# Two layers on eight cores: last weight blocks placed in early key and value memory, a long sum in one bank, rows normalised before the last share is added

## The chip, the cores and the metric

The kernel runs on all eight cores of one Trainium2 chip, each a copy of the same program on its own data. The time is that of the slowest core, in microseconds (us) of the device. Each core has a tensor engine (PE) that multiplies into eight PSUM banks of 128 x 512 float32, a vector engine (DVE), a scalar engine (ACT), GpSimd (POOL) and SyncE (SP), which issues the transfers here.

## What is computed

Inputs are x (2 x 512 x 1024) and a context (2 x 1024 x 1024). Each core owns 128 rows of x. Cut to its steps, the reference is:

```python
x = x + fake_quant(layernorm(x)) @ fake_quant(ctx)
x = x + (h @ W_base.T + b_base) + lora(h, top 2 of 8 experts)          # h = layernorm(x)
q, k, v = h @ Wq.T, ctx @ Wk.T, ctx @ Wv.T      # h = layernorm(x); 32 query heads, 8 key heads, width 128
out = softmax(rms(q) @ rms(k).T / sqrt(128) + mask) @ v
x = x + out @ Wo.T                              # Wo: 1024 x 4096
s = (h @ Wq2.T) @ keys.T                        # h = layernorm(x); 64 experts
gate = softmax over the 16 largest of s
x = x + ((h @ A.T) * gate) @ B.T * 2            # A: 512 x 1024, B: 1024 x 512
```

## The kernel before

**Weights in pieces.** Every large product runs in three passes of float16: each operand is split into a high half and what it leaves, the low half. Weights come in blocks of 128 x 4096 float32 (512 x 1024 of the matrix), each in four pieces of 128 x 1024. SP's `load_w` (L372) brings a piece into a ring of five staging buffers, ACT's `high` (L451, its activation is L456) writes the high half, DVE's `low` (L631, its operation is L633) the low half, and only then may SP load the fifth piece after it. `ITEMS` (L66) lists the blocks with the slot that holds each, `SPLITS` (L70) the pieces in order. Blocks O0 to O7 are the output weights, A and B those of the last layer. `SPLIT_WITH` (L85) says with which attention tile each piece is split; both engines go through it at the tile's end.

**Attention.** The loop over 32 tiles (one head each, `TILES`) stands written out on each engine; four tiles make a group g that shares one key head, i is the tile's place in it. In tile t, PE does the scores of tile t + 3 (`score`, products L1105), eight transposes of the probabilities of tile t (`turn`, L1120), then in tiles 0 and 1 of a group the values of the group before (`weigh`, L1134) and in tiles 2 and 3 the group's share of the output: `share(g - 1, i - 2)` multiplies four heads by block O into `share_bank[n]`, n being the output half (products L987). ACT does the exponential of tile t + 2 (L542), divides (L555), and writes high halves of transposed probabilities (L597) and of values (`value_high`, L550). DVE inverts the sum (L849), every fourth tile divides (L854), writes the values' low half (`value_low`, L859), adds a finished share to the rows in `xa` (`share_add`, L866), adds the mask of tile t + 3 (L841), and writes two low halves of probabilities (L904). Values and second output half share bank 2, so `weigh` waits for the `share_add` of the second half. DVE, ACT and PE each work strictly in the written order; waits go over semaphores.

**The tail.** Behind tile 31 PE weighs the second half of group 7 (`weigh_half`, L1147), multiplies share 7 in two halves of its heads, runs 12 products on a bank of no use (`warm`, L994), and goes on with the last layer: transposes of the normalised rows h (L1001), router product (L1215), key product (L1239), expert product z (L1222), transposes of the gated z (L1246), output product y (L987). ACT splits what was turned (`split_turned`, L475; DVE's part is L683). DVE takes statistics of each half of the rows (`half_stats`, L660), a first guess of the inverse root (L133), normalises with that guess (L931) and makes good its error later in one factor per row, `lack` (L935 to L943), by which the scores are multiplied (L947). Then come the 16 largest (L949 to L958), the gate, and the gated z (L966). B's second piece gets its low half from POOL (L446).

## Time and profile before

| | us |
|---|---|
| median of three runs | 497.45 |
| lowest and highest of them | 430.32, 501.66 |
| the profiled execution | 430.89 |
| its span on the slowest core (core 4) | 429.1 |
| spans of the eight cores | 426.1 to 429.1 |
| PE, DVE, ACT, POOL busy | 417.4, 355.3, 271.6, 3.4 |

Busy time of PE is modelled and takes in the time in which a product drains, so a gap shorter than that doesn't show; the starts of products show it. The times in a timeline are from the first instruction of the span. Attention's tiles lie from about 238 to 399 us, the tail behind them.

### The profile page before, as it was taken

Reading aid. Unit: us, or ns where it says so; the run is one execution under the profiler, and the core shown is the slowest. Engines: PE = TensorE matmul, PEld = TensorE weight load, DVE = VectorE, ACT = ScalarE, POOL = GpSimd, SP = SyncE. Lnnn points to the kernel's source line nnn. Section 1 sums busy time; section 2 is a strip of 40 time slices with the busy share of each in tenths; the row PEclk is TensorE's granted clock in tenths of the full one; section 3 lists DMA queues with packets and bytes.
Section 4 is the critical chain, followed back from the end, with each engine's and each line's share of the span. In section 5 each row is a group of like instructions: output and inputs, shape, how many; then the busy total and the mean of one; then the engine's idle time right before and its main releaser. Section 6 shows DMA issues by size and latency. Waiting matters only on the chain.

```text
span 429.1 us, 6116 instructions; the slowest of 8 cores (426.1 to 429.1 us)
## 1 busy us (share of the span) xinstructions
PE 417.4 (97%) x2186; PEld 217.9 (51%) x2187; DVE 355.3 (83%) x774; ACT 271.6 (63%) x531; POOL 3.4 (1%) x11
## 2 busy tenths in 40 slices
PE   6899999999999999999999999999999999999996
PEld 2344444454455445555445555554555555556564
DVE  2567998891599999799995989999999988997983
ACT  3536866242346654666636868889888888886720
POOL 1000000000000000000000000000000000000100
PEclk9699999999999999999999999999999999999999
DMA  7955999371726666477760341454454334434701
GB/s 160 343 183 125 317 247 274 99 197 70 171 76 176 200 172 175 124 164 196 183 183 7 98 99 37 117 141 127 120 152 135 107 99 113 130 100 124 218 5 49
DMA packets 18350, 62.36 MB, mean 145 GB/s; under 512 B 2320, under 2 KB 2704, under 8 KB 18320
## 3 DMA queue, kind: packets, MB, share of 16 engines
q1 hardware_dynamic: 18320, 61.98, 52.7%
q8 instruction: 17, 0.28, 0.3%
q14 instruction: 13, 0.11, 0.1%
HBM read 61.45 MB, written 0.52 MB: 144 GB/s over the span
## 4 chain that ended last, share of the span: by engine, by line
PE 88%; DVE 7%; DMA 2%; issue 1%; SPq 0%; ACT 0%; DVEq 0%
PE psum L1028 48%; PE psum L987 14%; PE psum L1105 9%; PE psum L1134 7%; PE psum L1120 6%; DMA v_mem<-in_ctx_t 2%; PE psum L1039 2%; PE psum L1147 1%; DVE w_mem L633 1%; DVE c_mem L904 1%; DVE w_mem L841 1%; PE psum L1059 1%; PE psum L1001 1%; DVE k_mem L633 1%; DVE xa L866 0%
## 5 line engine op out<-in xcount | busy, mean ns | idle before, releaser
L1028 PE MATMUL psum<-w_mem,c_mem 128*128 128x512 f16 x768 | 172.8, 384 | 3.7 <-DVE w_mem L814 3.0
L1028 PEld LDWEIGHTS psum<-w_mem,c_mem 128*128 128x128 f16 x768 | 75.4, 99 | 94.2 <-issue 4.0
L633 DVE SCALAR_TENSOR_TENSOR w_mem<-stage,w_mem 128x1024 f16<-128x1024 f32 x86 | 102.6, 1219 | 3.6 <-ACT w_mem L456 3.0
L456 ACT ACTIVATE w_mem<-stage 128x1024 f16<-128x1024 f32 x86 | 88.5, 1068 | 5.0 <-DMA stage<-in_wblk 4.9
L503 ACT ACTIVATE junk<-psum 128x128 bf16<-128x128 f32 x96 | 25.2, 280 | 51.4 <-PE psum L1028 51.4
L597 ACT ACTIVATE c_mem<-psum 128x512 f16<-128x512 f32 x64 | 34.7, 596 | 21.4 <-PE psum L1120 21.4
L1105 PE MATMUL psum<-k_mem,q_mem 128*128 128x512 f16 x192 | 46.7, 379 | 0.4 <-DVE stat L841 0.3
L841 DVE CUSTOM_DVE_ANT_0 w_mem<-psum,maskt 128x1024 f32<-128x1024 f32 x32 | 39.0, 1220 | 7.7 <-PE psum L1105 4.7
L987 PE MATMUL psum<-w_mem,h_mem 128*128 128x512 f16 x192 | 43.9, 379 | 1.5 <-DVE h_mem L859 0.7
L1028 PE MATMUL psum<-w_mem,ht 128*128 128x512 f16 x192 | 42.9, 379 | 0.0
L904 DVE TENSOR_TENSOR c_mem<-psum,c_mem 128x512 f16<-128x512 f32 x64 | 41.1, 683 | 1.0 <-ACT c_mem L597 0.9
L542 ACT ACTIVATE w_mem<-w_mem,stat 128x1024 f32<-128x1024 f32 x32 | 36.9, 1154 | 3.7 <-DVE stat L841 3.7
L1134 PE MATMUL psum<-c_mem,v_mem 128*128 128x512 f16 x168 | 38.5, 379 | 0.0
L494 ACT ACTIVATE v_mem<-psum 128x512 f16<-128x512 f32 x16 | 9.5, 592 | 38.5 <-PE psum L1028 38.5
L1120 PE MATMUL psum<-ident,w_mem 128*128 128x128 f32 x256 | 33.2, 273 | 0.0
L1120 PEld LDWEIGHTS psum<-ident,w_mem 128*128 128x128 f32 x256 | 29.9, 140 | 6.2
L1105 PEld LDWEIGHTS psum<-k_mem,q_mem 128*128 128x128 f16 x192 | 18.6, 98 | 21.7 <-DVE stat L841 0.6
L1028 PEld LDWEIGHTS psum<-w_mem,ht 128*128 128x128 f16 x192 | 18.8, 98 | 21.1
L987 PEld LDWEIGHTS psum<-w_mem,h_mem 128*128 128x128 f16 x192 | 18.6, 98 | 21.4 <-issue 2.4
L555 ACT ACTIVATE w_mem<-w_mem,stat 128x1024 f32<-128x1024 f32 x25 | 28.7, 1149 | 0.0
L704 DVE SCALAR_TENSOR_TENSOR v_mem<-psum,v_mem 128x512 f16<-128x512 f32 x16 | 11.0, 686 | 18.3 <-ACT v_mem L494 18.3
L1134 PEld LDWEIGHTS psum<-c_mem,v_mem 128*128 128x128 f16 x168 | 16.4, 98 | 16.7
(156 smaller groups left out, 384.2 us busy)
## 6 DMA issues: line engine op xcount, KB each, us to landing
stage<-in_wblk SPq DMA_DIRECT2D x94, 512.0 KB, 5.2
k_mem<-in_ctx_kn SPq DMA_DIRECT2D x8, 512.0 KB, 6.7
v_mem<-in_ctx_t SPq DMA_DIRECT2D x6, 512.0 KB, 8.5
v_mem<-in_ctx_t SPq DMA_DIRECT2D x4, 256.0 KB, 7.8
stage<-in_wblk SPq DMA_DIRECT2D x4, 256.0 KB, 8.7
stage<-in_wra SPq DMA_DIRECT2D x1, 544.0 KB, 7.0
xa<-in_x SPq DMA_DIRECT2D x1, 512.0 KB, 9.9
stage<-in_lora_b SPq DMA_DIRECT2D x1, 512.0 KB, 6.0
```

What stands on the lines that cost most here:

```text
L456: nc.scalar.activation(parts(q, 0), staged(q), ACT.Copy, scale=WSC).then_inc(w_hi, 1)
L542: nc.scalar.activation(prob[r], prob[r], ACT.Exp, bias=stat[:, 0, r:r + 1], scale=-1.0, accum_out=stat[:, 1, r:r + 1]).then_inc(exped, 1)
L555: nc.scalar.activation(prob[r], prob[r], ACT.Copy, scale=stat[:, 2, r:r + 1]).then_inc(normed[0], 1)
L597: nc.scalar.activation(pt[g % 2][0][:, 4 * c:4 * c + 4, i * P:(i + 1) * P], turn_bank[c].rearrange("p (k n) -> p k n", k=4), ACT.Copy).the ...
L633: nc.vector.scalar_tensor_tensor(parts(q, 1), staged(q), WSC, parts(q, 0), ALU.mult, ALU.subtract)\
L841: nc.vector.tensor_tensor_reduce(out=prob[r].rearrange("p (n w) -> p n w", n=2), in0=psum[:, score_bank(t):score_bank(t) + 2, :], in1=mask ...
L904: nc.vector.tensor_tensor(part[1], turn_bank[c].rearrange("p (k n) -> p k n", k=4), part[0], ALU.subtract).then_inc(p_lo, 1)
L987: ins = nc.tensor.matmul(dst, left[k][l], right[k][r], start=(first and k == 0 and (l, r) == PASSES[0]), stop=(last and k == n - 1 and (l, ...
L1028: ins = nc.tensor.matmul(bank[u % UNIT_BANKS], left, w[r][:, k, :], start=(k == 0 and (l, r) == PASSES[0]), stop=(k == KC - 1 and (l, r) = ...
L1105: ins = nc.tensor.matmul(bank[score_bank(t) + n], qt[l][:, t, :], kt[r][:, g, n * W512:(n + 1) * W512], start=((l, r) == PASSES[0]), stop= ...
L1120: ins = nc.tensor.transpose(turn_bank[c][:, j * P:(j + 1) * P], prob[t % RING_E][:, k * P:(k + 1) * P], ident[:, :])
L1134: ins = nc.tensor.matmul(value_bank(g), v[l][:, g // HG, k, g % HG * P:(g % HG + 1) * P], pt[g % 2][r][:, k, :], start=(k == 0 and (l, r) ...
```

## The change

- A and B move to other memory. Block A is held by the key memory of groups 0 to 3, free once 16 tiles are scored; B by the value memory of the same groups, free once four groups are weighed (`slot_free`). A's four pieces are split with tiles 19, 23, 27 and 29, each behind an O piece of that tile. B's first two stand at tile 31, the other two in the tail.
- O2's and O3's pieces stand at tiles 10, 11, 11, 12 and 13, 14, 15, 15, in place of 9, 10, 11, 12 and 12, 13, 14, 15.
- The first output half (n = 0, bank 7) is summed in its bank over groups 0 to 6: no `share_add(g, 0)` for g below 6. `ADDED` lists the ones left.
- Statistics are taken of the rows before share 7 is added. The rows' mean after share 7 comes from 12 products of one column (the heads by the mean of O7's weights, whose sums ACT's `accum_out` gives) between the two halves of share 7. Rows are centred and scaled by the root's first guess, taken from those earlier statistics, and the share is added to h from PSUM, times that guess.
- The true variance of h comes from squares summed on ACT; a second inverse root, `gain`, with three steps, stands between and behind the 16 largest, and the exponential takes it as its scale. Share 7 is added to `xa` later, one half ahead of the gate, one ahead of the last output.
- The 12 `warm` products, POOL's operation and its two semaphores go. Banks of the last layer change.

```diff
          ("Q4", W_Q + 4, 2), ("Q5", W_Q + 5, 1), ("Q6", W_Q + 6, 2), ("Q7", W_Q + 7, 2)]
 ITEMS += [(f"O{g}", W_O + g, 2 if g % 2 else 0) for g in range(NG)] + [("A", W_A, 3), ("B", W_B, 4)]
-FIRST, SPLITS = {}, []
+A_WITH = {19: 0, 23: 1, 27: 2, 29: 3}
+A_ITEM = len(ITEMS) - 2
+FIRST, A_PIECES, SPLITS = {}, [], []
 for n, (name, _, _) in enumerate(ITEMS):
     FIRST[name] = len(SPLITS)
-    SPLITS += [(n, c) for c in range(2 if name == "S" else PIECES)]
+    if name != "A":
+        for c in range(2 if name == "S" else PIECES):
+            SPLITS.append((n, c))
+            if name[0] == "O" and HG * int(name[1]) + c in A_WITH:
+                A_PIECES.append(len(SPLITS))
+                SPLITS.append((A_ITEM, A_WITH[HG * int(name[1]) + c]))
...
 SPLIT_WITH = {0: (56, 57)}
+O_WITH = (3, 3, 4, 5, 6, 7, 8, 9, 10, 11, 11, 12, 13, 14, 15, 15)
+FIRST_O = [name for name, _, _ in ITEMS].index("O0")
 for g in range(NG):
     for c in range(PIECES):
-        t = (3, 3, 4, 5)[c] if g == 0 else HG * g + c + max(3 - g, 0)
-        SPLIT_WITH[t] = SPLIT_WITH.get(t, ()) + (FIRST[f"O{g}"] + c,)
+        t = O_WITH[HG * g + c] if g < 4 else HG * g + c
+        SPLIT_WITH[t] = SPLIT_WITH.get(t, ()) + (SPLITS.index((FIRST_O + g, c)),)
+        if t in A_WITH:
+            SPLIT_WITH[t] += (A_PIECES[A_WITH[t]],)
 SPLIT_WITH[NH - 2] += SPLIT_WITH[NH - 1]
-SPLIT_WITH[NH - 1] = (FIRST["A"], FIRST["A"] + 1)
-POOLED = FIRST["B"] + 1
+SPLIT_WITH[NH - 1] = (FIRST["B"], FIRST["B"] + 1)
 TILES = NH
...
-        w_slot += [[k_mem[:, (2 * n + l) * BLK:(2 * n + l + 1) * BLK] for l in range(2)] for n in range(2)]
+        w_slot += [[m[:, 2 * l * BLK:(2 * l + 1) * BLK] for l in range(2)] for m in (k_mem, v_mem)]
...
+        ADDED = [(g, 1) for g in range(NG - 2)] + [(g, n) for g in (NG - 2, NG - 1) for n in range(2)]
+
+        def added(g, n):
+
+            return ADDED.index((g, n)) + 1
+
...
-                    nc.scalar.activation(parts(q, 0), staged(q), ACT.Copy, scale=WSC).then_inc(w_hi, 1)
+                    if ITEMS[item][0] == "O7":
+                        nc.scalar.activation(parts(q, 0), staged(q), ACT.Copy, scale=WSC,
+                                             accum_out=w_sum[:, c:c + 1]).then_inc(w_hi, 1)
+                    else:
+                        nc.scalar.activation(parts(q, 0), staged(q), ACT.Copy, scale=WSC).then_inc(w_hi, 1)
...
-                for q in range(FIRST["A"] + 2, FIRST["B"]):
-                    high(q)
+                high(FIRST["B"] + 2)
                 value_high(NG - 1, 1)
-                for q in range(FIRST["B"], len(SPLITS)):
-                    high(q)
-                    if q == POOLED:
-
-                        nc.scalar.activation(staged(q), staged(q), ACT.Copy, scale=WSC).then_inc(w_scaled, 1)
-
+                high(FIRST["B"] + 3)
...
                 split_turned(2, h4_bank)
+                for c in range(2):
+                    square_sum(c)
...
-                    if i == 3 and g >= 1:
+                    if i == 3 and (g - 1, 0) in ADDED:
                         share_add(g - 1, 0)
...
                     if t == TILES - 1:
                         value_low(NG - 1, 0)
+                        dve.wait_ge(share_used, added(NG - 2, 0))
+                        dve.sem_inc(gate, 1)
+                        half_stats(0)
...
                 share_add(NG - 2, 1)
-                for q in range(FIRST["A"] + 2, FIRST["B"]):
-                    low(q)
+                dve.wait_ge(share_used, added(NG - 2, 1))
+                dve.sem_inc(gate, 1)
+                half_stats(1)
                 value_low(NG - 1, 1)
-                low(FIRST["B"])
+
+
+                dve.wait_ge(w_hi, FIRST["B"])
+                link(nc.vector.tensor_scalar(w_mean[0][:, :], w_sum[:, :], 1.0 / D, None, ALU.mult))
+                nc.vector.scalar_tensor_tensor(w_mean[1][:, :], w_sum[:, :], 1.0 / D, w_mean[0][:, :],
+                                               ALU.mult, ALU.subtract).then_inc(mean_lo, 1)
+                whole_stats()
+                first, first_w, first_eps, centre, gain = (st[:, i:i + 1] for i in (15, 16, 17, 18, 19))
+                link(first_rsqrt(nc, st[:, 14:15], first))
+                link(nc.vector.tensor_scalar(first_w, first, IWSC, None, ALU.mult))
+                link(nc.vector.tensor_scalar(first_eps, first, first, LN_EPS, ALU.mult, ALU.mult))
+                low(FIRST["B"] + 2)
+
+
+                dve.wait_ge(mean_done, 1)
+                link(nc.vector.scalar_tensor_tensor(centre, mean_bank, IWSC, st[:, 12:13], ALU.mult, ALU.add))
+                link(nc.vector.tensor_scalar(h[:, :], xa[:, :], centre, first, ALU.subtract, ALU.mult))
                 for n in range(2):
-                    share_add(NG - 1, n)
-                    dve.wait_ge(share_used, 2 * (NG - 1) + n + 1)
+                    dve.wait_ge(share_done, 2 * (NG - 1) + n + 1)
+                    nc.vector.scalar_tensor_tensor(h[:, n * W512:(n + 1) * W512], share_bank[n], first_w,
+                                                   h[:, n * W512:(n + 1) * W512], ALU.mult, ALU.add).then_inc(h_done, 1)
+                low(FIRST["B"] + 3)
+                split_turned(2, h4_bank)
+
+
+                dve.wait_ge(sq_summed, 2)
+                var, half_y = st[:, 14:15], st[:, 13:14]
+                root = Links(dve, root_links)
+                root(nc.vector.tensor_tensor(var, sq_sum[:, 0:1], sq_sum[:, 1:2], ALU.add))
+                root(nc.vector.tensor_scalar(var, var, 1.0 / D, first_eps, ALU.mult, ALU.add))
+                root(first_rsqrt(nc, var, gain))
+
...
+                root_square()
+                root_scale()
+                root_step()
+                root.wait()
+                root_square()
                 dve.wait_ge(sc_done, 1)
...
+                link.mark(nc.vector.tensor_copy(sco, rq_bank[:, 256:256 + NX]))
+                root_scale()
+                chain_wait()
+                link.mark(nc.vector.max(m16[:, 0, :], sco))
+                root_step()
+                chain_wait()
+                link.mark(nc.vector.match_replace(rep2a, m16[:, 0, :], sco, -BIG))
+                root.wait()
+                root_square()
+                chain_wait()
+                link.mark(nc.vector.max(m16[:, 1, :], rep2a))
+                root_scale()
+                root_step()
+                root.wait()
+                nc.vector.tensor_scalar(sc2[:, 0:1], m16[:, 0, 0:1], -1.0, gain, ALU.mult, ALU.mult).then_inc(exp2_ask, 1)
+                chain_wait()
                 link(nc.vector.match_replace(rep2b, m16[:, 1, :], rep2a, -BIG))
+                share_add(NG - 1, 0)
                 dve.wait_ge(exp2_done, 1)
...
+                    if half:
+
+                        pe.wait_ge(o_lo, NG + 1)
+                        pe.wait_ge(mean_lo, 1)
+                        product(mean_bank, [[x[:, i * P:(i + 1) * P] for x in ot[(NG - 1) % 2]] for i in range(HG)],
+                                [[x[:, i:i + 1] for x in w_mean] for i in range(HG)]).then_inc(mean_done, 1)
                     for n in range(2):
                         share(NG - 1, n, range(half * HG // 2, (half + 1) * HG // 2))
```

Rows of the built programs show where this puts instructions (a row is number, line, operation, destination <- sources, shape, and how many in a row). DVE, tiles 9 to 12 of the attention loop, before. L633 is the low half of a weight piece; rows 530 and 548 hold two.

```order
529 L696 SCALAR_TENSOR_TENSOR q_mem<-psum,wqk,q_mem 128x512
530 L633 SCALAR_TENSOR_TENSOR w_mem<-stage,w_mem 128x1024 x2
531 L849 RECIPROCAL stat<-stat 128x1
532 L859 TENSOR_TENSOR h_mem<-psum,h_mem 128x512
...
545 L841 ISA w_mem,stat<-psum,maskt 128x1024
546 L841 ISA stat 128x1
547 L904 TENSOR_TENSOR c_mem<-psum,c_mem 128x4x128 x2
548 L633 SCALAR_TENSOR_TENSOR w_mem<-stage,w_mem 128x1024 x2
549 L849 RECIPROCAL stat<-stat 128x1
```

The same place after the change, where L659 is the low half of a piece, L892 `share_add`, L885 `value_low`, L867 the mask:

```order
528 L722 SCALAR_TENSOR_TENSOR q_mem<-psum,wqk,q_mem 128x512
529 L659 SCALAR_TENSOR_TENSOR w_mem<-stage,w_mem 128x1024
530 L875 RECIPROCAL stat<-stat 128x1
531 L885 TENSOR_TENSOR h_mem<-psum,h_mem 128x512
...
537 L867 ISA w_mem,stat<-psum,maskt 128x1024
538 L867 ISA stat 128x1
539 L930 TENSOR_TENSOR c_mem<-psum,c_mem 128x4x128 x2
540 L659 SCALAR_TENSOR_TENSOR w_mem<-stage,w_mem 128x1024 x2
541 L875 RECIPROCAL stat<-stat 128x1
542 L892 SCALAR_TENSOR_TENSOR xa<-psum,xa 128x512
```

Tile 9 ends with one piece in place of two (row 529), tile 11 has lost its `share_add` ahead of the mask and ends with two pieces (row 540), and the `share_add` of tile 12 (row 542) stands behind them.

DVE from the addition of share 6's second half to the normalised rows, before (L633 pieces, L859 `value_low`, L866 `share_add`, L660 to L667 and L133 the statistics and the guess, L931 h):

```order
657 L866 SCALAR_TENSOR_TENSOR xa<-psum,xa 128x512
658 L633 SCALAR_TENSOR_TENSOR k_mem<-stage,k_mem 128x1024 x2
659 L859 TENSOR_TENSOR h_mem<-psum,h_mem 128x256
660 L633 SCALAR_TENSOR_TENSOR k_mem<-stage,k_mem 128x1024
661 L866 SCALAR_TENSOR_TENSOR xa<-psum,xa 128x512
662 L660 BN_STATS st<-xa 128x6
663 L866 SCALAR_TENSOR_TENSOR xa<-psum,xa 128x512
664 L660 BN_STATS st<-xa 128x6
665 L666 BN_AGGR st<-st 128x2
666 L667 TENSOR_SCALAR st<-st 128x1
667 L133 TENSOR_SCALAR st<-st 128x1
668 L931 TENSOR_SCALAR h<-xa,st 128x512 x2
```

And after it (L885, L892, L686 to L693 and L143 the same; L951 and L952 the weights' mean; L963 the centre; L964 and L967 h):

```order
656 L892 SCALAR_TENSOR_TENSOR xa<-psum,xa 128x512
657 L686 BN_STATS st<-xa 128x6
658 L885 TENSOR_TENSOR h_mem<-psum,h_mem 128x256
659 L951 TENSOR_SCALAR w_mean<-w_sum 128x4
660 L952 SCALAR_TENSOR_TENSOR w_mean<-w_sum,w_mean 128x4
661 L692 BN_AGGR st<-st 128x2
...
666 L659 SCALAR_TENSOR_TENSOR v_mem<-stage,v_mem 128x1024
667 L963 SCALAR_TENSOR_TENSOR st<-psum,st 128x1
668 L964 TENSOR_SCALAR h<-xa,st 128x1024
669 L967 SCALAR_TENSOR_TENSOR h<-psum,st,h 128x512 x2
```

The second statistics (row 657) now stand ahead of the second `value_low` (row 658), the first ones do too, ahead of these rows; one piece is left behind it (row 666), and behind share 7 DVE has only the two operations of row 669. PE, in the same place, before (L987 share 7, L994 `warm`, L1001 transposes of h):

```order
162 L1147 MATMUL psum<-c_mem,v_mem 128x256 x24
163 L987 MATMUL psum<-w_mem,h_mem 128x512 x24
164 L994 MATMUL psum<-ones 128x512 x12
165 L1001 MATMUL psum<-ident,h 128x128 x8
166 L1215 MATMUL psum<-ht,wq_s 16x128 x16
```

After:

```order
162 L1211 MATMUL psum<-c_mem,v_mem 128x256 x24
163 L1051 MATMUL psum<-w_mem,h_mem 128x512 x12
164 L1051 MATMUL psum<-w_mean,h_mem 128x1 x12
165 L1051 MATMUL psum<-w_mem,h_mem 128x512 x12
166 L1065 MATMUL psum<-ident,h 128x128 x8
```

The 12 products of one column stand in the middle of the share, and nothing between the share and the transposes.

## Rows read from the trace of the kernel before

**Rows 1.** The page: PE's busy time, share of the span, instructions.

```profile
PE 417.4 (97%) x2186; PEld 217.9 (51%) x2187; DVE 355.3 (83%) x774; ACT 271.6 (63%) x531; POOL 3.4 (1%) x11
```

**Rows 2.** Timeline of PE, attention: start, duration, what, count, [idle <- releaser].

```profile
295.89 1.04 PE L1120 MATMUL psum<-ident,w_mem 128*128 128x128 f32 x8
297.56 2.75 PE L987 MATMUL psum<-w_mem,h_mem 128*128 128x512 f16 x12 [0.63 <-issue]
...
315.72 1.04 PE L1120 MATMUL psum<-ident,w_mem 128*128 128x128 f32 x8
316.90 2.75 PE L987 MATMUL psum<-w_mem,h_mem 128*128 128x512 f16 x12
...
363.60 1.04 PE L1120 MATMUL psum<-ident,w_mem 128*128 128x128 f32 x8
364.48 2.75 PE L1134 MATMUL psum<-c_mem,v_mem 128*128 128x512 f16 x12
```

**Rows 3.** Timeline of DVE, end of tile 9 and start of tile 10.

```profile
294.45 2.35 DVE L633 SCALAR_TENSOR_TENSOR w_mem<-stage,w_mem 128x1024 f16<-128x1024 f32 x2
...
296.79 0.67 DVE L859 TENSOR_TENSOR h_mem<-psum,h_mem 128x512 f16<-128x512 f32 x1
```

**Rows 4.** Timeline of DVE, tile 23 and the start of tile 24.

```profile
359.18 1.23 DVE L841 CUSTOM_DVE_ANT_0 w_mem<-psum,maskt 128x1024 f32<-128x1024 f32 x1 [0.49 <-PE psum L1105]
...
361.54 1.23 DVE L633 SCALAR_TENSOR_TENSOR w_mem<-stage,w_mem 128x1024 f16<-128x1024 f32 x1
...
362.76 0.69 DVE L866 SCALAR_TENSOR_TENSOR xa<-psum,xa 128x512 f32<-128x512 f32 x1
```

**Rows 5.** Timeline of DVE, the tail.

```profile
403.77 0.41 DVE L859 TENSOR_TENSOR h_mem<-psum,h_mem 128x256 f16<-128x256 f32 x1
...
405.81 0.69 DVE L866 SCALAR_TENSOR_TENSOR xa<-psum,xa 128x512 f32<-128x512 f32 x1 [0.50 <-PE psum L987]
...
408.08 0.69 DVE L660 BATCH_NORM_STATS2 st<-xa 128x6 f32<-128x512 f32 x1
...
409.54 1.00 DVE L931 TENSOR_SCALAR h<-xa,st 128x512 f32<-128x512 f32 x2
...
411.54 1.29 DVE L683 TENSOR_TENSOR ht<-psum,ht 128x512 f16<-128x512 f32 x2
...
413.62 2.36 DVE L633 SCALAR_TENSOR_TENSOR k_mem<-stage,k_mem 128x1024 f16<-128x1024 f32 x2
415.90 0.28 DVE L947 TENSOR_SCALAR c_mem<-psum,st 128x64 f32<-128x64 f32 x1
...
418.84 0.42 DVE L966 TENSOR_TENSOR c_mem<-psum,c_mem 128x256 f32<-128x256 f32 x1
```

**Rows 6.** Timeline of PE and ACT, the tail.

```profile
401.73 5.34 PE L987 MATMUL psum<-w_mem,h_mem 128*128 128x512 f16 x24
...
410.14 1.11 PE L1001 MATMUL psum<-ident,h 128*128 128x128 f32 x8 [0.48 <-DVE h L931]
...
410.84 1.09 ACT L475 ACTIVATE ht<-psum 128x512 f16<-128x512 f32 x2 [1.20 <-PE psum L1001]
...
413.10 0.61 PE L1215 MATMUL psum<-ht,wq_s 128*16 128x128 f16 x8
414.41 0.43 PE L1239 MATMUL psum<-keys,rq 16*128 16x64 f32 x2
...
422.29 4.08 PE L987 MATMUL psum<-k_mem,c_mem 128*128 128x256 f16 x30
```

**Rows 7.** Groups by line, shapes apart: count, busy us, mean ns, idle before.

```profile
L142 DVE SCALAR_TENSOR_TENSOR ss<-ss 128x4 f32<-128x4 f32 x72 | 11.7, 163 | 2.5
...
L987 PE MATMUL psum<-q_mem,ht 128*128 128x136 f16 x24 | 1.6, 223 | 0.0
```

**Rows 8.** PE's first products (timeline), and busy times with the clock of 412 to 420 us.

```profile
1.28 6.34 PE L994 MATMUL psum<-ones 128*128 128x512 f16 x20 [1.28 <-POOL off L438]
...
412.00:420.00 8.00, 6.90 (x68) 5.48 (x65) 6.48 (x22) 0.82 (x3) 0.00 (x0) 1.00 0.01 2
```

More of the change, by code:

```diff
@@ L943, in _ @@
-                link(nc.vector.tensor_tensor(lack, lack, s, ALU.mult))
-                for q in range(POOLED + 1, len(SPLITS)):
-                    low(q)
-                dve.wait_ge(sc_done, 1)
-                link(nc.vector.tensor_scalar(sco, rq_bank[:, 256:256 + NX], lack, None, ALU.mult))
-                dve.sem_inc(gate, 1)
-                link(nc.vector.max(m16[:, 0, :], sco))
-                nc.vector.tensor_scalar(sc2[:, 0:1], m16[:, 0, 0:1], -1.0, None, ALU.mult).then_inc(exp2_ask, 1)
@@ L972, in _ @@
                         .then_inc(z_lo, 1)
+                share_add(NG - 1, 1)
                 for i, (n, cols) in enumerate(LAST_PIECES):
+                    dve.wait_ge(share_used, added(NG - 1, n))
                     dve.wait_ge(y_done, i + 1)
@@ L1127, in weigh @@
                         if g:
-                            pe.wait_ge(share_used, 2 * g)
+                            pe.wait_ge(share_used, added(g - 1, 1))
                         else:
```

82 lines of the change are left out of this document (39 added, 43 removed).

## The prediction

> **What bounds the kernel now.** I read the page's busy shares first: TensorE (PE) is busy 97% of a 429.1 us span [rows 1], so whatever the other engines save counts only where PE waits for them. Next the timeline of PE through the attention loop, tile by tile. In the loop's second half a tile begins its 8 transposes every 4.76 us and the products behind them start 0.88 us later (363.60, 364.48), with no gap: PE sets the pace there. In the first half a few gaps are left. Before the share product at 297.56 PE lost 297.56 - 295.89 - 0.88 = 0.8 us, before the one at 316.90 0.3 us [rows 2]. VectorE (DVE) shows the cause of the first: it ran two weight pieces (294.45, 2.35 us), and only then `value_low` (296.79, 0.67 us), whose low half the share product reads [rows 3]. Last the tail, from the last share product on. Here the order of time is one chain through DVE: two additions and two statistics after the share (405.81 to 408.8), normalised rows at 409.54, transposes at 410.14, split (411.54), two weight pieces (413.62 to 415.9), the expert choice (415.90 to 418.84), then PE to the end [rows 5, 6]. PE idles in it, so a microsecond taken from this chain is a microsecond of the kernel.
>
> The profiled execution took 430.89 us, 1.79 more than its span. The median of the three runs shown is 497.45 and the lowest 430.32; the sum is made against 430.89, which lies by the lowest.
>
> **Attention, O pieces moved.** O2 and O3 now come at tiles 10, 11, 11, 12 and 13, 14, 15, 15 in place of 9 to 12 and 12 to 15. So tile 9 has one piece instead of two. One piece costs DVE 2.28/2 = 1.14 us from start to start (413.62 to 415.90 for two [rows 5]), so `value_low` at tile 10 comes about a microsecond earlier and the 0.8 us go. Tile 12 likewise loses its second piece, and the 0.3 us before the share product of tile 14 go. Gain 1.1 us. Bounds: nothing, if the wait falls on ScalarE's half of the same value instead, and 1.1.
>
> **Attention, six additions less.** The first output half stays in bank 7, so DVE saves one addition of 0.69 us in each of tiles 7, 11, 15, 19, 23 and 27. None of them is a term: in such a tile DVE waits 0.49 us for the scores right after the addition, so PE hardly sees it. What counts is what fills the room: tiles 11 and 15 now hold two O pieces, tiles 19, 23 and 27 an O and an A piece. Take the tile at 359.18 [rows 4]: mask and low halves take 2.36 us, one piece and the reciprocal 1.22, then the next tile's addition of the second half, 0.69 us from 362.76, ends at 363.45. PE needs that addition before it may weigh the next group into bank 2, at 364.48 [rows 2], so it has 1.03 us to spare. A second piece pushes it 1.14 us back, to 364.59, and a finished DVE result has reached PE after about 0.1 us (296.79 + 0.67 = 297.46 to 297.56 [rows 2, 3]). PE then waits 0.2 us, in each of tiles 12, 16, 20, 24 and 28: 1.0 us in all. Bounds: 0, if the real end is 0.2 us earlier than the rounded rows, and 3.3, if each of the five falls behind by the 1.14 - 0.49 = 0.65 us that DVE really overruns and ScalarE, which gets the same pieces, doesn't catch up; over four tiles both have room, so I take 1.0, near the row. Tile 29 gets an A piece too, but has no mask left to compute, so I cost it at nothing: `value_low` of tile 30 then ends near 393.0, just ahead of the share product. If that cover is short it costs some 0.2 us.
>
> The waits of PE on `share_used` ahead of the first output half are gone at nothing: the additions they named had ended long before. SP's loads keep their ring of five; every A piece is asked for four to five pieces ahead, about 20 us, so they are hidden, and the tail no longer waits for a load.
>
> **Tail, the rows.** After the change DVE has two weight pieces and the first statistics behind tile 31, then the addition of share 6, the second statistics and the second `value_low`, which ends near 403.9 (404.2 before, 403.77 + 0.41 [rows 5]). Before, two pieces stood there in place of two statistics. The mean weights are two tiny operations, ready near 404.2. PE now puts 12 one-column products ahead of the share's second half, which it enters at 401.73 + 2.6 = 404.3. The nearest row, 24 matmuls of 136 columns with a full set of weights each in 1.6 us, gives 0.06 us apiece [rows 7]: 0.7 us on the path. Bounds 0.3 and 1.3. The Trainium skill's page "TensorE: Matmul & The Clock Gate", section "LDWEIGHTS (loading the stationary operand)", has a weight load take its columns over 1.2, 107 ns here; by it the twelve would cost 1.3 us and the sum be 0.6 us less favourable. The row of 136 columns, 60 ns apiece with full weights, doesn't agree with that, so the sum goes by the row. The share so ends at 407.07 + 0.7 = 407.8 on PE [rows 6].
>
> Meanwhile DVE aggregates and starts the root (0.8 us, as from 408.8 to 409.54), makes two more small values (0.2 each), one piece (1.14), the centre (0.2) and the wide normalise (at most 1.0, as the two halves): from 404.0 this is 407.6. Then each half of the share is added to h in 0.68 us. The second half is ready for DVE near 408.0, so h is complete at 408.7. Before, h was complete at 409.54 + 1.00 = 410.5 [rows 5]. Gain 1.8 us.
>
> DVE then does the last weight piece before the split: it ends near 409.9, and ScalarE's high halves, 0.6 us after each pair of transposes (410.14 to 410.84 for the first [rows 6]), are ready near 410.2. The low halves end at 411.2 in place of 412.8. Gain 1.6.
>
> **Tail, the choice.** Router product, copy and key product take 413.10 to some 414.9 after the low halves' end [rows 6], so 2.1 us after it: scores at 413.3. Before, DVE took them at 415.90 only, because of two pieces. That alone would gain 2.6 us. Against it stands the exact root: the squares on ScalarE (two of some 0.7 us, an estimate from 1.09/2 for a copy of that width [rows 6] and the reading of the sum; done near 411.7) and seven small operations of about 0.2 (0.16 each by the row, 0.2 with the semaphore [rows 7]) end at 413.0, just covered. Then five more root steps and their waits stand between the scores and the gate, about 1.0 us, and the addition of the first output half, 0.6, stands there too: 415.90 to 418.84 was 2.94 us and becomes 4.5. So the first gated product starts at 413.3 + 4.5 = 417.8 in place of 418.84. **Gain 1.0 us**, bounds 0 (squares late, root uncovered, 1.0 lost) and 2.0 (the steps fill the gaps between the old ones). From there both programs run alike; the second addition lies beside PE's last products.
>
> Sum: -1.1 + 1.0 - 1.0 = -1.1. Time 430.89 - 1.1 = **429.8 us**.
>
> **Rivals.**
> A. The second piece costs PE nothing (the 0.2 us was rounding) or the root steps fill gaps: -1.1 - 1.0 and up to another 1.0, so 427.8 to 428.8. For it: DVE idles 0.49 us in such a tile. Against: that idle lies behind the addition, not ahead of it.
> B. Slower, by one mechanism: DVE becomes the bound of the loop. It decides once a tile with two pieces is not made good within its group, that is once it costs PE more than 0.5 us each: -1.1 + 3.3 - 1.0 = +1.2, or +2.2 if the tail, too, gains nothing: 432.1 to 433.1. For it: 2.36 + 2.28 + 0.08 = 4.7 us of a 4.76 us tile. Against: the other three tiles hold 4.2.
> C. Slower: the 12 warm-up products are gone and PE's clock falls in the tail. Before, the clock is granted at 1.00 in 412 to 420 us although PE has gaps [rows 8]; but it had the warm-up just ahead. In the first microseconds 20 such products take 6.34 us, where a full clock gives 12 of them 2.75/12 = 0.23 us each [rows 2, 8]: at 1.2 GHz they need twice their time. The 30 products at the end take 4.08 us [rows 6] and would take 8; with the transposes and the products ahead of them that is 4 to 7 more: 434 to 437. PE's wait is now under 1 us, since h follows the share directly, which speaks against it. The Trainium skill's page "TensorE: Matmul & The Clock Gate", in "Part 1: The HAM clock gate", says that an array left idle falls back to half its clock, by which this rival would be the outcome; the slow first products agree with such a state.
> D. The change does nothing: the moved pieces gain 1.1 and lose 1.0, and the tail's chain is as long as it was, 430.5 to 431.2.
>
> **How the numbers follow.** Forecast (429.0 to 430.4) 0.47, A 0.2, D 0.16, B 0.08, C 0.06, something unforeseen 0.03. The 80% range reaches over all of A and the edge of B, and leaves C out: 427.8 to 432.2. A measurement of this kernel can tell about 2%, 8.6 us, from no change. PE's idle is 11.7 us in all, so no case reaches that on the fast side; only C's end and the unforeseen come near on the slow side: faster 0.02, same 0.94, slower 0.04.
>
> **What would show it.** Right: share products of tiles 10 and 14 start 0.88 us after their transposes; the weigh of tiles 12, 16, 20, 24 and 28 starts 0.2 us late; the last share ends 0.7 us later relative to its start; h is complete some 1.8 us earlier; between the scores' copy and the first gated product lie 4.5 us. Wrong: gaps over 0.5 us in those five tiles, a granted clock below 1.00 after 408 us, DVE waiting for the squares, or ScalarE for a load.

## The result, and the profile after

Against the kernel before, the change measures a ratio of 0.9929 (95% interval 0.9917 to 0.994). Its four runs took 427.06 to 428.0 us, median 427.47, and the profiled one 427.26 with a span of 425.5. In some executions one die shows a lower granted clock and the time is some per cent longer (497.45 and 501.66 us of before); every median and ratio from here on leaves those out, and before then took 430.32 and 430.47 us. So the change saves 3.0 us. That is under 2%, to which the forecast had given a chance of 0.94, but it is more than the 1.1 us forecast, and 427.47 lies just below the range. By the profiles it is 3.6 us of span.

The page's busy line of the kernel after:

```profile
PE 415.1 (98%) x2187; PEld 216.6 (51%) x2187; DVE 353.7 (83%) x779; ACT 271.3 (64%) x538; POOL 1.3 (0%) x10
```

Beside [rows 1], PE has 2.3 us less work: the 12 warm-up products are gone (2.75 us) and 12 products of one column have come (0.44). Its idle time went from 11.7 to 10.4 us. To see where the span went I cut both timelines of PE at the same events. First the attention loop, from tile 0's transposes to the second half of the last weigh, with tiles 10 and 24 between them:

```profile
239.09 1.04 PE L1184 MATMUL psum<-ident,w_mem 128*128 128x128 f32 x8
...
295.19 1.04 PE L1184 MATMUL psum<-ident,w_mem 128*128 128x128 f32 x8
296.07 2.75 PE L1051 MATMUL psum<-w_mem,h_mem 128*128 128x512 f16 x12
...
362.28 1.04 PE L1184 MATMUL psum<-ident,w_mem 128*128 128x128 f32 x8
363.30 2.76 PE L1198 MATMUL psum<-c_mem,v_mem 128*128 128x512 f16 x12
...
398.10 2.78 PE L1211 MATMUL psum<-c_mem,v_mem 128*128 128x256 f16 x24
```

From 239.09 to 398.10 are 159.01 us; the same two rows of before stand at 239.80 and 399.11, 159.31 apart. So the loop gained 0.3 us. The gap of tile 10 is gone (296.07 - 295.19 = 0.88, before 1.67 [rows 2]), and tile 14's too, but the weigh of tile 24 starts 1.02 us after its transposes where it was 0.88, and so do those of tiles 12, 16, 20 and 28. The loop's start, 239.80 in before and 239.09 here, differs by 0.7 us, though the change touches nothing ahead of it. Over the eight cores of one execution this start lies anywhere from 236.9 to 239.8 us in before and from 237.1 to 239.1 in the change, so the 0.7 us are chance; with them the two profiles lie 3.6 us apart, where the timing has 3.0.

Then the tail, from the last share's start (400.72, before 401.73). PE:

```profile
400.72 2.75 PE L1051 MATMUL psum<-w_mem,h_mem 128*128 128x512 f16 x12
403.31 0.44 PE L1051 MATMUL psum<-w_mean,h_mem 128*128 128x1 f16 x12
403.62 2.75 PE L1051 MATMUL psum<-w_mem,h_mem 128*128 128x512 f16 x12
406.42 1.45 PE L1065 MATMUL psum<-ident,h 128*128 128x128 f32 x8
...
409.64 0.61 PE L1282 MATMUL psum<-ht,wq_s 128*16 128x128 f16 x8
```

And DVE in the same stretch:

```profile
405.62 1.54 DVE L967 SCALAR_TENSOR_TENSOR h<-psum,st,h 128x512 f32<-128x512 f32 x2
407.08 1.21 DVE L659 SCALAR_TENSOR_TENSOR v_mem<-stage,v_mem 128x1024 f16<-128x1024 f32 x1
408.21 1.28 DVE L709 TENSOR_TENSOR ht<-psum,ht 128x512 f16<-128x512 f32 x2
409.96 0.16 DVE L976 TENSOR_TENSOR st<-sq_sum 128x1 f32<-128x1 f32 x1 [0.47 <-ACT junk L638]
...
411.17 0.16 DVE L981 SCALAR_TENSOR_TENSOR st<-st 128x1 f32<-128x1 f32 x1
411.42 0.23 DVE L1001 COPY c_mem<-psum 128x64 f32<-128x64 f32 x1
411.56 0.15 DVE L985 TENSOR_TENSOR st<-st 128x1 f32<-128x1 f32 x1
411.78 0.23 DVE L1004 MAX8 m<-c_mem 128x8 f32<-128x64 f32 x1
...
412.59 0.23 DVE L1011 MAX8 m<-c_mem 128x8 f32<-128x64 f32 x1
...
413.24 0.08 DVE L1017 MATCH_VALUE_LOAD c_mem<-m,c_mem 128x8 f32 x1
...
413.55 0.69 DVE L892 SCALAR_TENSOR_TENSOR xa<-psum,xa 128x512 f32<-128x512 f32 x1
414.16 0.21 DVE L1020 SCALAR_TENSOR_TENSOR c_mem<-c_mem 128x64 f32<-128x64 f32 x1
...
415.15 0.42 DVE L1028 TENSOR_TENSOR c_mem<-psum,c_mem 128x256 f32<-128x256 f32 x1
```

Times after the start of the last share, with before from [rows 5, 6]:

| event | before | forecast | after |
|---|---|---|---|
| h complete (DVE) | 8.81 | 7.0 | 6.44 |
| low halves of h end (DVE) | 11.10 | 9.5 | 8.77 |
| scores taken (DVE) | 14.17 | 11.6 | 10.70 |
| first gated product (DVE) | 17.11 | 16.1 | 14.43 |

The tail gained 17.11 - 14.43 = 2.68 us, and behind the gated product both kernels run alike (10.26 us to the span's end before, 10.35 after). 0.3 + 2.7 are the 3.0 us of the timing. PE hardly waits for h any more: the share's last product ends at 406.37 and the transposes start at 406.42. They take 1.45 us where [rows 6] have 1.11, because the last four wait for h's second half (complete at 407.16).

### The profile page after: what moved, and what is told of

Its sections match the earlier page's. It is cut to its first block, busy times and chain, and to the rows that moved or that the text cites. A ratio compares the mean times of both kernels' runs of the same rounds, so it can differ in the third digit from the quotient of the medians.

```text
span 425.5 us, 6125 instructions; the slowest of 8 cores (423.8 to 425.5 us)
## 1 busy us (share of the span) xinstructions
PE 415.1 (98%) x2187; PEld 216.6 (51%) x2187; DVE 353.7 (83%) x779; ACT 271.3 (64%) x538; POOL 1.3 (0%) x10
## 4 chain that ended last, share of the span: by engine, by line
PE 88%; DVE 6%; DMA 3%; SPq 1%; issue 1%; ACT 0%; DVEq 0%
PE psum L1092 46%; PE psum L1051 14%; PE psum L1169 9%; PE psum L1198 7%; PE psum L1184 6%; DMA stage<-in_wblk 3%; PE psum L1103 2%; DVE w_mem L659 1%; PE psum L1211 1%; DVE c_mem L930 1%; DVE w_mem L867 1%; PE psum L1123 1%; SPq L421 1%; PE psum L1065 1%; SPq L419 1%
## 5 line engine op out<-in xcount | busy, mean ns | idle before, releaser
L659 DVE SCALAR_TENSOR_TENSOR w_mem<-stage,w_mem 128x1024 f16<-128x1024 f32 x86 | 102.6, 1220 | 4.0 <-ACT w_mem L479 3.4
L479 ACT ACTIVATE w_mem<-stage 128x1024 f16<-128x1024 f32 x82 | 84.3, 1068 | 5.2 <-DMA stage<-in_wblk 5.2
L867 DVE CUSTOM_DVE_ANT_0 w_mem<-psum,maskt 128x1024 f32<-128x1024 f32 x32 | 39.0, 1220 | 8.6 <-issue 8.3
```

The source lines that it names most:

```text
L479: nc.scalar.activation(parts(q, 0), staged(q), ACT.Copy, scale=WSC).then_inc(w_hi, 1)
L659: nc.vector.scalar_tensor_tensor(parts(q, 1), staged(q), WSC, parts(q, 0), ALU.mult, ALU.subtract)\
L867: nc.vector.tensor_tensor_reduce(out=prob[r].rearrange("p (n w) -> p n w", n=2), in0=psum[:, score_bank(t):score_bank(t) + 2, :], in1=mask ...
```

## The experiments

The first four shared one chip, on which before took 429.77 us; the next four another, with 429.73. The last three shared a third, with 437.47, on which the granted clock is lower early in a run and the attention loop starts at 240 to 249 us; from there on the loop and the tail take the same time as on the others. Each ratio is against before on its own chip.

### One table alone: the order of the O pieces

The kernel before, with nothing but the new order of O2 and O3.

```diff
+O_WITH = (3, 3, 4, 5, 6, 7, 8, 9, 10, 11, 11, 12, 13, 14, 15, 15)
-        t = (3, 3, 4, 5)[c] if g == 0 else HG * g + c + max(3 - g, 0)
+        t = O_WITH[HG * g + c] if g < 4 else HG * g + c
```

> The kernel before, with only the tiles of O2's and O3's pieces taken from the change (10, 11, 11, 12 and 13, 14, 15, 15). Theory (value_low late behind two pieces is what held the share products of tiles 10 and 14): both gaps go, 1.1 us less; the two tiles that now hold two pieces, 11 and 15, cost the weigh behind them 0.15 us each, as in the profile of the change; from the first transposes to the second half of the last weigh 0.8 us less, in all 0.8 us less. Rival (the rest of the change made those gaps go): no change. Rival (without the room that the first half's additions leave, a tile of two pieces holds 5.3 us of DVE against 4.76): each costs 0.6 us, so 0.1 us more in all.

429.05 us, ratio 0.998 (0.9963 to 0.9998). The timeline of PE:

```profile
295.64 1.04 PE L1121 MATMUL psum<-ident,w_mem 128*128 128x128 f32 x8
296.52 2.75 PE L988 MATMUL psum<-w_mem,h_mem 128*128 128x512 f16 x12
...
305.16 1.04 PE L1121 MATMUL psum<-ident,w_mem 128*128 128x128 f32 x8
306.18 2.76 PE L1135 MATMUL psum<-c_mem,v_mem 128*128 128x512 f16 x12
```

Tile 10's share product starts after 0.88 us, tile 12's weigh after 1.02. From tile 0's transposes to the last weigh are 158.54 us, 0.77 less than before: 1.1 gained, two times 0.14 lost. So a piece that is moved out of a tile brings what PE waited for there, 0.8 and 0.3 us, and not the 1.14 us that it takes DVE; where it goes, it costs 0.14.

### The tail's two causes apart

The change with the tail's chain of before (rows normalised after the share, warm-up, no means), so that of the tail only the weight piece that left the chain is new. The core of the edit, in which the normalise ahead of the share and the additions behind it become the old ones:

```diff
-                    nc.vector.scalar_tensor_tensor(h[:, n * W512:(n + 1) * W512], share_bank[n], first_w,
-                                                   h[:, n * W512:(n + 1) * W512], ALU.mult, ALU.add).then_inc(h_done, 1)
...
+                warm(y_bank[0], WARM_NORM)
```

> The change without its new tail: A and B in early key and value memory with their pieces moved, the first half summed in its bank, the O order, but behind the last share the chain of before (additions, statistics, rows normalised, error made good by a factor), with 12 warm-up products and one weight piece left in that chain in place of two. Theory (two separate gains in the tail, 1 us from the pieces that stood ahead of the scores and 1.7 from the rows): from the start of the last share to the first gated product 17.1 us become 16.1; the whole 1.3 us less than before. Rival (all of the tail's gain comes from the rows, the pieces lay beside PE's router and key products): 17.1 stays, the whole 0.3 us less.

428.37 us, ratio 0.9959 (0.9943 to 0.9976). DVE's timeline near the scores, on a core whose last share starts at 399.13:

```profile
411.02 1.23 DVE L646 SCALAR_TENSOR_TENSOR v_mem<-stage,v_mem 128x1024 f16<-128x1024 f32 x1
412.27 0.28 DVE L957 TENSOR_SCALAR c_mem<-psum,st 128x64 f32<-128x64 f32 x1
...
415.21 0.42 DVE L976 TENSOR_TENSOR c_mem<-psum,c_mem 128x256 f32<-128x256 f32 x1
```

One piece stands ahead of the scores where two stood, and the gated product comes 16.08 us after the share's start. So of the tail's 2.68 us, 1.03 come from the piece (17.11 - 16.08) and 1.65 are what the rows normalised ahead bring, net of what the new root and the addition cost (16.08 - 14.43). The rival, that the piece lay beside PE's products and cost nothing, fell.

### Is the warm-up needed?

The kernel before without its 12 warm-up products; a dummy's result is used nowhere, so nothing of the output is left out.

```diff
-                warm(y_bank[0], WARM_NORM)
```

> The kernel before without its 12 warm-up products; nothing else. PE then has nothing for 3 us ahead of the transposes of the last layer. Theory (PE's clock stays granted over such a gap, so the products can go for nothing): same time within 0.3 us, granted clock 1.00 to the end. Rival (they kept the clock): PE's products behind 410 us take up to twice their time, 4 to 7 us more.

430.59 us, ratio 1.0017 (0.9998 to 1.0036): 0.7 us more by the ratio, which the interval doesn't tell from nothing. On its slowest core PE idles 3.81 us ahead of h:

```profile
409.31 1.97 PE L1001 MATMUL psum<-ident,h 128*128 128x128 f32 x8 [3.81 <-DVE h L931]
```

The same core in stretches of 4 us (the last three figures are the granted clock, the share of DMA and GB/s):

```profile
408.00:412.00 4.00, 2.69 (x16) 2.35 (x17) 3.22 (x8) 1.85 (x3) 0.97 (x1) 0.56 0.00 0
412.00:416.00 4.00, 4.00 (x30) 2.70 (x28) 3.64 (x7) 0.27 (x1) 0.00 (x0) 0.59 0.02 4
416.00:420.00 4.00, 3.92 (x34) 3.26 (x35) 2.73 (x14) 0.35 (x1) 0.00 (x0) 1.00 0.00 0
```

The clock falls near half, the lower of its two levels (1.2 and 2.4 GHz), after the idle stretch: the transposes take 1.97 us where [rows 6] have 1.11. The Trainium skill's page "TensorE: Matmul & The Clock Gate", in "Part 1: The HAM clock gate (the "warmup" mystery)", has an idle array fall back to the half clock; these rows agree with that. My theory, that the clock stays granted over the gap, fell on every core: on the other seven PE idles 3.1 to 3.3 us, and all eight show between 0.50 and 0.76 in 408 to 412 us. All are back at 1.00 from 416 on, before the 30 last products, which rival C had charged at half clock.

From the last share's start to the first gated product (DVE) the eight cores take 17.3 to 19.1 us, where seven cores of before take 17.1 and one 17.3. On the slowest, 2.0 us are lost, and not all of them to the clock: h is complete 9.56 us after the share's start there, 0.75 later than in before, since DVE's normalise took 1.75 us in place of 1.00 while POOL's operation ran beside it:

```profile
406.85 2.12 POOL L446 TENSOR_TENSOR k_mem<-stage,k_mem 128x1024 f16<-128x1024 f32 x1 [404.81 <-ACT stage L614]
407.96 1.75 DVE L931 TENSOR_SCALAR h<-xa,st 128x512 f32<-128x512 f32 x2
```

Of the eight cores of this run and the eight of before, two more have such an overlap, and they take 1.21 and 1.24 us; the thirteen without one take 1.00. No run tests the overlap by itself, but nothing else in the rows differs. So about 1.25 us on this core are the clock's. Rival C's mechanism is real, but it costs 0.2 to 1.3 us of a core's tail and not 4 to 7. The change escapes it because it closes the gap, not because a gap would be harmless: its granted clock is 1.00 in 403 to 412 and in 412 to 425 us. POOL's operation is gone from it too.

### What the five late weighs wait for

The change, with the addition of the second output half put between the two pieces of tiles 11, 15, 19, 23 and 27 in place of the start of the next tile.

```diff
-                    if i == 0 and g >= 2:
+                    if i == 0 and g >= 2 and t - 1 not in ADD_AT_END:
                         share_add(g - 2, 1)
...
-                    for q in SPLIT_WITH.get(t, ()):
+                    for n, q in enumerate(SPLIT_WITH.get(t, ())):
+                        if n == 1 and t in ADD_AT_END:
+                            share_add(g - 1, 1)
                         low(q)
```

> The change, with share_add of the second half put between the two weight pieces at the end of tiles 11, 15, 19, 23 and 27, in place of the start of the next tile. Theory (the second piece pushes that addition behind the moment at which PE wants bank 2): the weigh of tiles 12, 16, 20, 24 and 28 starts 0.88 us behind its transposes again, in place of 1.02: 0.7 us less than the change. Rival (PE waits there for the low halves of probabilities or for ScalarE's pieces, not for the addition): the 1.02 stays, no change.

425.67 us, ratio 0.9903 (0.9874 to 0.9932). DVE, whose second piece of tile 23 now follows this addition:

```profile
359.95 0.68 DVE L893 SCALAR_TENSOR_TENSOR xa<-psum,xa 128x512 f32<-128x512 f32 x1
```

PE, the same tile:

```profile
360.87 1.04 PE L1187 MATMUL psum<-ident,w_mem 128*128 128x128 f32 x8
361.74 2.75 PE L1201 MATMUL psum<-c_mem,v_mem 128*128 128x512 f16 x12
```

All five weighs start 0.87 or 0.88 us after their transposes, and the stretch to the last weigh is 158.21 us, 0.80 less than in the change. In the change the addition ended at 363.24 and the weigh began at 363.30:

```profile
362.57 0.67 DVE L892 SCALAR_TENSOR_TENSOR xa<-psum,xa 128x512 f32<-128x512 f32 x1
```

PE had waited for that addition; with it moved, PE stands still there for nothing.

### The price of a one-column product

The change with the twelve products of the row means made three times over.

```diff
-                        product(mean_bank, [[x[:, i * P:(i + 1) * P] ...
+                        for twice in range(3):
+                            ins = product(mean_bank, [[x[:, i * P:(i + 1) * P] ...
```

> The change with its 12 one-column products written three times over (36). Theory (a product of one column with full weights goes every 26 ns, as the 0.31 us of the 12 in the profile of the change say): 0.6 us more between the two halves of the last share, 0.6 us more in all. Rival (60 ns apiece, the spacing of products of 136 columns, which the prediction took, and the first 12 were hidden in part behind the product before them): 1.4 us more.

427.38 us, ratio 0.9938 (0.9914 to 0.9962).

```profile
402.87 1.05 PE L1051 MATMUL psum<-w_mean,h_mem 128*128 128x1 f16 x36
403.78 2.75 PE L1051 MATMUL psum<-w_mem,h_mem 128*128 128x512 f16 x12
```

36 products take 403.78 - 402.87 = 0.91 us, 25 ns each; the twelve took 403.62 - 403.31 = 0.31, 26 ns each. The gated product comes 15.03 us after the share's start, 0.60 more for 24 products. Each has a full set of 128x128 weights loaded for it. The Trainium skill's page "TensorE: Matmul & The Clock Gate", in "LDWEIGHTS (loading the stationary operand)", has 107 ns for such a load; one behind another, the 24 would cost 2.6 us, an estimate from that figure. A load's own row in the trace is close to it, 95 to 98 ns, but the loads overlap, so the spacing is 25 ns. The same page of the Trainium skill, in "Back-to-back issue gap", has an issue floor of about 25 ns for products of few columns, and the rows agree with that.

### The addition behind the gate

The change with the first output half's addition (0.6 us of DVE) moved behind the first gated product.

```diff
-                share_add(NG - 1, 0)
                 dve.wait_ge(exp2_done, 1)
...
+                    if half == 0:
+                        share_add(NG - 1, 0)
```

> The change, with the addition of share 7's first half moved from ahead of the gate to behind the first gated product, where DVE idles 0.94 us for ScalarE. Theory (it costs what of its 0.6 us the exponential doesn't hide: ScalarE's exponential is done 0.47 us after it is asked for, and DVE is ready for it 0.2 us sooner): 3.73 us from the scores' copy to the first gated product become 3.4, 0.3 us less in all. Rival (it stands fully on the path): 0.6 less. Rival (DVE would wait for the exponential anyway): no change.

426.86 us, ratio 0.9933 (0.9912 to 0.9954).

```profile
411.77 0.22 DVE L1001 COPY c_mem<-psum 128x64 f32<-128x64 f32 x1
...
414.25 0.23 DVE L1019 SCALAR_TENSOR_TENSOR c_mem<-c_mem 128x64 f32<-128x64 f32 x1 [0.39 <-ACT c_mem L647]
...
415.26 0.42 DVE L1027 TENSOR_TENSOR c_mem<-psum,c_mem 128x256 f32<-128x256 f32 x1
```

From the copy to the product are 3.49 us instead of 3.73. Without the addition DVE waits 0.39 us for ScalarE's exponential. So 0.24 us is all there was, visible in the profile on all eight cores and too little for the timing.

### All moves together

Both moves, and besides them the last weight piece sent behind the second gated product and ScalarE's first square sum put ahead of its copies.

```diff
+                square_sum(0)
                 split_turned(2, h4_bank)
...
-                low(FIRST["B"] + 3)
                 split_turned(2, h4_bank)
...
+                    else:
+                        low(FIRST["B"] + 3)
```

> The change with four moves: additions between the two pieces of tiles 11 to 27, the first half's addition behind the first gated product, B's last weight piece split by DVE behind the second gated product (PE waits for it only ahead of its second half of products), and ScalarE's first sum of squares ahead of its copies of the turned rows. Theory: 0.8 us from the attention loop, 0.3 from the addition, 0.3 from the piece and the squares, since the low halves then end 0.3 us sooner and the root starts 0.8 us sooner: 1.4 us less than the change, ratio to before near 0.989. Rival (the tail is bound by PE's router product and ScalarE's copy, which the piece doesn't touch): 0.8 to 1.1 less.

425.47 us, ratio 0.9903 (0.9887 to 0.9918). The piece is out of DVE's chain, and DVE now stands still for 0.90 us ahead of the scores:

```profile
409.82 0.23 DVE L1003 COPY c_mem<-psum 128x64 f32<-128x64 f32 x1 [0.90 <-PE psum L1312]
...
413.31 0.42 DVE L1029 TENSOR_TENSOR c_mem<-psum,c_mem 128x256 f32<-128x256 f32 x1
```

Its share starts at 399.13, so the product comes 14.18 us later, as with the addition's move alone (14.19). The last 8 router products start 8.92 us after the share's start here (408.05) as in the change (409.64 - 400.72), and the scores are taken at 10.69 and 10.70. DVE's low halves end at 8.50 in place of 8.77, and nothing comes sooner for it. Between h and the scores PE's transposes and router products, with ScalarE's copies, are the bound, and the piece that the forecast had put on the path lay beside them. ScalarE's first square sum didn't hold its copies up: they start 6.39 us after the share's start in both. So my expectation of 1.4 us less than the change fell, and the rival's came: 0.8 us from the loop and 0.25 from the tail.

### The root's steps in a row

The change with the five root steps behind one another, none of them between two dependent operations.

```diff
-                root_scale()
                 chain_wait()
                 link.mark(nc.vector.max(m16[:, 0, :], sco))
-                root_step()
...
+                root_square()
+                root_scale()
+                root_step()
+                root.wait()
```

> The change with its last five root steps in a row behind the second maximum, in place of between the operations on the 16 largest. Theory (between two dependent operations on DVE lie 0.1 us of waiting, into which an independent small one fits at almost no cost; the prediction charged each with 0.2): 0.5 to 0.6 us more from the scores' copy to the first gated product. Rival (a small operation costs its 0.2 us wherever it stands): same time.

427.21 us, ratio 0.9942 (0.9924 to 0.9959).

```profile
409.89 0.23 DVE L1001 COPY c_mem<-psum 128x64 f32<-128x64 f32 x1
410.26 0.23 DVE L1003 MAX8 m<-c_mem 128x8 f32<-128x64 f32 x1
...
411.39 0.16 DVE L989 SCALAR_TENSOR_TENSOR st<-st 128x1 f32<-128x1 f32 x1
411.58 0.16 DVE L981 SCALAR_TENSOR_TENSOR st<-st 128x1 f32<-128x1 f32 x1
411.78 0.16 DVE L985 TENSOR_TENSOR st<-st 128x1 f32<-128x1 f32 x1
...
414.21 0.42 DVE L1028 TENSOR_TENSOR c_mem<-psum,c_mem 128x256 f32<-128x256 f32 x1
```

Copy to product takes 4.32 us, 0.59 more than in the change. In a row each step costs 0.19 to 0.20 us, and three steps were moved there from between the others. Where they had stood they cost nothing: copy to maximum is 0.37 us here with no step between, and 0.36 in the change with one (411.42 to 411.78).

### The output half that is summed in its bank, undone

The change, with the first output half again added by DVE in every group.

```diff
-        ADDED = [(g, 1) for g in range(NG - 2)] + [(g, n) for g in (NG - 2, NG - 1) for n in range(2)]
+        ADDED = [(g, n) for g in range(NG) for n in range(2)]
```

> The change with the first output half added to the rows in every group again (bank 7 is not summed over groups; PE waits for each addition), all else kept. Theory (an addition of 0.6 us ahead of the mask falls into the 0.49 us for which DVE waits there for the scores, and only 0.1 to 0.2 us of it come through): the weigh of tiles 12, 16, 20, 24 and 28 starts some 1.15 us behind its transposes in place of 1.02, 0.7 us more in all at most. Rival (the sum in the bank is what makes room for the second piece): 0.6 us more in each of the five, 3 us more, and the gain of the change is gone.

434.25 us, ratio 0.9932 (0.9881 to 0.9983), where the change on that chip has 0.9933. The five gaps are as they were, and the stretch to the last weigh is 159.00 us as in the change. DVE in the tile before one of them:

```profile
364.46 1.23 DVE L867 CUSTOM_DVE_ANT_0 w_mem<-psum,maskt 128x1024 f32<-128x1024 f32 x1 [0.50 <-PE psum L1169]
```

In the change DVE idles 1.10 us at that place:

```profile
357.87 1.23 DVE L867 CUSTOM_DVE_ANT_0 w_mem<-psum,maskt 128x1024 f32<-128x1024 f32 x1 [1.10 <-issue]
```

So the addition of 0.6 us fits in the time in which DVE waits for scores. I had expected 0.7 us more in the loop, and that fell: summing in the bank saves DVE work and, in the loop, no time. In the tail this version's gated product does come later, 14.65 us after the share's start in place of 14.43, on all eight cores: DVE idles 0.31 us ahead of the aggregate of its statistics, released by nothing that the profile shows. Whether that hangs on the additions, these runs don't show, and 0.2 us is too little for the timing.

### A version ahead of both, and the change again

The change with the addition between the pieces and the addition behind the gate, that is the two moves that had shown a gain, and beside it the change itself on the same chip.

> The change with only the two moves that showed in a profile: additions between the two pieces of tiles 11 to 27, and the first half's addition behind the first gated product. Theory: 0.8 and 0.24 us less than the change, 1.0 in all, ratio to before near 0.990; the low halves' piece and the squares, left where the change has them, cost nothing, so it is as fast as the version with all four moves. Rival (those two moves did count): 0.3 us slower than that version.

> The change itself once more, on the same chip as its variants. Theory: ratio to before 0.993 as at first, 1.0 us above the version with two moves.

433.20 us, ratio 0.9898 (0.9864 to 0.9932), and for the change 434.69, ratio 0.9933 (0.9907 to 0.9959). The combined version is 1.0% under before. By its own profile the loop takes 158.2 us and the gated product comes 14.18 us after the share's start, 0.8 and 0.25 less than in the change. The two ratios differ by 0.35%, 1.5 us, and their intervals overlap, so the 1.0 us rests on the profiles; the timing has the same sign and can't give the size.

## Why the forecast was right and wrong

**Direction.** Faster, by less than 2%, as forecast, and for the reasons given: PE bounds the kernel, and only its gaps and DVE's chain in the tail could be had. The time is 2.3 us under the forecast of 429.8. Some 0.5 of them are no term of the sum: it was made against 430.89, the profiled execution, where the timing has 430.32 and 430.47. The loop gave 0.2 more than its two terms, and the tail 1.6.

**"Attention, O pieces moved": right.** The gaps of tiles 10 and 14 went, 1.1 us (shown alone by the first experiment).

**"Attention, six additions less": the mechanism right, the size a third too large.** The five tiles named were the five that fell behind, for the reason named: the pushed addition of the second half (shown by putting it between the pieces). The term was 0.2 us each, 1.0 in all; it measured 0.14 to 0.15, 0.7 in all. That the saved additions themselves are worth nothing in the loop is shown by undoing them. Rival B, DVE as the loop's bound, did not come: none of the five lost more than 0.15 us.

**"Tail, the rows": the term of the twelve products was mis-sized.** I charged 0.06 us apiece, from products of 136 columns, 0.7 in all; they cost 0.31, near the lower bound of 0.3. (It also set the 107 ns of one weight load against those 60 ns; the two don't contradict one another, as each of these loads takes 98 ns by its row and they overlap.) h so came at 6.44 us after the share's start and not at 7.0. The step also let the scores follow from DVE's chain, last piece, then low halves. The run with all moves shows a second chain just as long beside it, over PE and ScalarE: without the piece the scores come no sooner.

**"Tail, the choice": this step failed.** It said that the stretch from the scores' copy to the first gated product grows from 2.94 to 4.5 us: 1.0 for root steps and their waits, and 0.6 for the addition behind them. It grew to 3.73. The rows of before beside those of the change:

```profile
417.14 0.23 DVE L954 MAX8 m<-c_mem 128x8 f32<-128x64 f32 x1
417.51 0.09 DVE L956 MATCH_VALUE_LOAD c_mem<-m,c_mem 128x8 f32 x1
...
417.83 0.23 DVE L958 SCALAR_TENSOR_TENSOR c_mem<-c_mem 128x64 f32<-128x64 f32 x1
```

From the copy to the second maximum the change takes 1.17 us (411.42 to 412.59), 0.07 less than before (415.90 to 417.14), though three root steps stand there. The two steps behind it lengthen the path by 0.28 (412.59 to 413.24 is 0.65, before 0.37). The addition costs its 0.6 (413.24 to 414.16 is 0.92, before 0.32). So on this path the root steps cost 0.2 in place of 1.0. The maximum starts 0.37 us after the copy that it reads, whose own row is 0.23, and a root step of 0.15 fits in between; I had charged each step 0.2 as if it stood in the chain. Nor do the two costs add up, as the sum had them do: without the addition the stretch is 3.49 us, because ScalarE's exponential, which is asked for behind the last root step, then ends last. The root steps alone so cost 0.55 against before, and the addition 0.24 on top.

The squares were covered, as forecast, but barely. DVE did wait 0.47 us for them, which the forecast had listed as a sign of being wrong; yet the last root operation ahead of the scores ends at 411.33 and the scores' copy starts at 411.42, as long after PE's key product as in the run with all moves, where the root was done well before. So the lower bound did not come true.

The miss in the tail, 16.07 forecast and 14.43 measured, is 1.64 us. It is made up of 0.40 (the products), 0.13 and 0.17 (h's second half and the split), 0.17 (router to scores) and 0.77 (the choice). Rival A, with 0.2 of the chance, had the cause of the largest part, the root steps in the gaps; its other condition, that the second piece costs PE nothing, did not come, and its 427.8 to 428.8 us lie above the measured time as well. Rival C did not come: PE waits for h's second half only, with no idle stretch like that of the run without warm-up. Rival D did not come either.

## What to carry to other kernels

A small operation that nothing in the chain waits for can cost nothing between two operations that depend on one another, and costs its full 0.2 us behind its own kind: price it by where it stands, not by its row. Before an instruction is costed as work on the path, look whether the engine would otherwise wait there for another; for that reason the last weight piece cost nothing and six additions less saved nothing in the loop. When pieces are packed two to a tile, put what the next engine waits for between them: that was worth 0.8 us more than the 3.0 us of the change.

## What I had not expected of the chip

A product of one column with weights of its own takes 25 to 26 ns, less than half of one with 136 columns and as full a set: 60 ns, from the 1.6 us of the 24 in [rows 7] less the 0.22 of the last one. TensorE's clock fell on all eight cores behind 3.1 to 3.8 us without work (0.50 to 0.76 granted in 408 to 412 us) and was full again from 416 on, before the longest run of products; the whole run lost 0.7 us by it, if anything. And DVE's normalise took 1.21, 1.24 and 1.75 us in place of 1.00 just where POOL's operation ran beside it.
